# TensorE's attention loop over pairs of head groups, written out in full

### What is the reference?

```python
x = x + attn(layernorm(x))        # the part that the change touches
x = x + ffn(layernorm(x))         # routed experts: silu(gate) * up, then down
# attn, for each batch and head:
scores = einsum('bhqd,bhkd->bhqk', q, k) / sqrt(hd)
scores = where(causal, scores, neg)
out = einsum('bhqk,bhkd->bhqd', softmax(scores), v)
return out.transpose(0, 2, 1, 3).reshape(B, S, D) @ wo + bo
```

### What was edited?

In `attend`, the loop in TensorE's program is replaced by sixteen calls of `group` with constant arguments. What `group` issues, its order and the other engines' programs stay; the counts that TensorE waits for are constants in all groups, where the loop had them computed from the register `it`.

```diff
-            with pe.Fori(0, GROUPS // 2 - 1) as it:
-                for k in range(2):
-                    group(it * 2 + k, k, it)
-            group(GROUPS - 2, 0, GROUPS // 2 - 1)
-            group(GROUPS - 1, 1, GROUPS // 2 - 1, after=False)
+            for n in range(GROUPS):
+                group(n, n % 2, n // 2, after=n < GROUPS - 1)
```

### What does the profiler show before the change?

How to read it: one execution, slowest core, us unless ns; L and a number is a source line. 1 busy time by engine, 2 the same in 40 slices (tenths; PEclk the granted TensorE clock), 3 DMA queues, 4 the chain that set the end, 5 groups by cost and what they waited for, 6 DMA issues and landing times. The chain is left out here.

```text
span 3210.5 us, 61280 instructions
## 1 busy us (share of the span) xinstructions
PE 2916.3 (91%) x19520; PEld 1924.1 (60%) x19520; DVE 2471.1 (77%) x4286; ACT 1496.0 (47%) x1975; POOL 528.7 (16%) x684
## 2 busy tenths in 40 slices
PE   6865999998989999999899996899999999999999
PEld 5653444444444444444444443788888888888888
DVE  6867787887888878878788872777777777777776
ACT  2320666666666757666676675222222222222221
POOL 5650011110111111101111113311111111111100
PEclk9985999999999989999999997999999999999999
DMA  5884021111121112112111111200101001110000
GB/s 177 291 278 106 23 53 51 49 41 51 50 63 34 50 47 60 40 48 52 51 49 41 40 44 59 57 27 28 34 28 27 28 28 31 37 33 27 28 7 14
DMA packets 186190, 183.15 MB, mean 57 GB/s; under 512 B 32176, under 2 KB 131888, under 8 KB 185904
## 3 DMA queue, kind: packets, MB, share of 16 engines
q1 hardware_dynamic: 185904, 179.29, 19.2%
HBM read 109.98 MB, written 69.21 MB: 56 GB/s over the span
## 5 line engine op out<-in xcount | busy, mean ns | idle before, releaser
L840 DVE TENSOR_REDUCE at_part<-at_psm 128x1 f32<-128x512 f32 (+5 forms) x1584 | 1353.2, 887 | 294.4 <-PE at_psm L901 219.3
L773 ACT ACTIVATE at_probs<-at_pss 128x1024 f32<-128x1024 f32 (+3 forms) x1280 | 1079.7, 895 | 521.0 <-PE at_pss L885 515.8
L901 PE MATMUL at_psm<-at_k,at_q 48*128 48x512 f32 (+2 forms) x3584 | 803.0, 373 | 163.7 <-DVE at_part L840 105.6
L901 PEld LDWEIGHTS at_psm<-at_k,at_q 48*128 48x128 f32 x3584 | 453.3, 192 | 744.9 <-DVE at_part L840 579.5
L970 PE MATMUL at_pso<-at_probs,at_v 128*32 128x512 f32 (+3 forms) x5120 | 617.5, 555 | 0.3 <-POOL at_probs L731 0.2
L885 PE MATMUL at_pss<-at_q,at_k 50*128 50x512 f32 (+3 forms) x2560 | 601.8, 405 | 4.7 <-ACT at_probs L773 4.0
L1188 ACT ACTIVATE fe_silu<-fe_psg 128x512 f32<-128x512 f32 x256 | 153.1, 598 | 894.3 <-PE fe_psu L1411 894.0
L1411 PE MATMUL fe_psg<-fe_x2s,fe_w_ex 128*128 128x512 f32 x1536 | 405.1, 398 | 20.2 <-DVE fe_h_f L1298 11.1
L1411 PE MATMUL fe_psu<-fe_x2s,fe_w_ex 128*128 128x512 f32 x1536 | 402.2, 396 | 0.0
L1423 PE MATMUL fe_psd<-fe_w_ex,fe_h 128*128 128x256 f32 x3072 | 393.3, 284 | 0.7 <-DVE fe_x L1312 0.7
L1423 PEld LDWEIGHTS fe_psd<-fe_w_ex,fe_h 128*128 128x128 f32 x3072 | 382.8, 191 | 9.3 <-DVE fe_h L1304 0.9
(11 more groups left out here) (117 smaller groups left out, 1706.4 us busy)
## 6 DMA issues: line engine op xcount, KB each, us to landing
v_all<-pr_v SPq DMA_DIRECT2D x64, 256.0 KB, 4.2
at_q<-q_hi SPq DMA_DIRECT2D x256, 64.0 KB, 2.3
at_k<-k_hi SPq DMA_DIRECT2D x256, 64.0 KB, 2.3
at_v<-v_all SPq DMA_DIRECT2D x64, 256.0 KB, 3.7
pr_x<-in_L_attn_x_dram SPq DMA_DIRECT2D x16, 512.0 KB, 4.4
q_hi<-pr_qk_h SPq DMA_DIRECT2D x16, 512.0 KB, 2.8
q_lo<-pr_qk_l SPq DMA_DIRECT2D x16, 512.0 KB, 3.8
k_hi<-pr_qk_h SPq DMA_DIRECT2D x16, 512.0 KB, 4.6
```

Source lines behind the costliest of these rows:

```text
L773: act.activation(probs[u % RING][:, 2 * half:2 * half + 2, first:], ps_s[half][:, :, first:], ACT.Exp, scale=HD ** -0.5).then_inc(exp_read ...
L840: dve.tensor_reduce(out, values, AX_X, ALU.max).then_inc(reduced, 1)
L901: ins = pe.matmul(ps_m[:, bank, first:first + many * P], q_st[k][stack, h // 2, query:query + P], k_st[k][stack, h // 2, key:key + many * ...
```

### What were the times without the change?

| | |
|---|---|
| time, median of 3 runs | 3242.81 us (3210.21 to 3273.4) |
| profiled execution | 3212.23 us, span 3210.5 us |
| TensorE busy | 2916.3 us (91%) |
| VectorE busy | 2471.1 us (77%) |
| ScalarE busy | 1496.0 us (47%) |
| GpSimd busy | 528.7 us (16%) |
| mean granted TensorE clock | 0.96 |

### What did the forecast say?

TensorE was taken to set the pace in attention; removing six pauses of about 8 us saves about 48 us, giving about 3165 us from 3212 or 3195 from 3243; 3182 us was forecast, 8 chances in 10 between 3140 and 3225.

### Did it help?

Change in run time: -1.5%.

The changed kernel takes 3192.8 us, the median of 20 runs (3167.56 to 3252.36); the kernel before takes 3240.13 us, also of 20 (3208.07 to 3277.95). The ratio is 0.985, with a 95% interval of 0.982 to 0.988. The profiled execution after took 3196.11 us, its span is 3194.4 us, and its mean granted clock 0.961. Runs of either kernel lie some per cent apart with the granted clock, and the ratio leaves out those that lie over 1.5% above the fastest of the same kernel, six of the 20 after. Two profiles alone therefore don't show the whole difference.

The account below looks back on a forecast made before the run.

Parts of the forecast that it names:

- The pause costs more than its length: TensorE at a way back in attention: 3.25 us idle plus about 5 us of full-speed work lost, about 8 us.
- the sum: All six ways back of TensorE's attention loop removed: 6 x 8, about 48 us saved.
- VectorE gives back little: In attention, TensorE's idle time before matmuls for VectorE may grow and give back a few of the 48 us.
- Constants in place of registers free nothing that shows: In TensorE's attention program, waits on constants instead of registers free nothing that shows.
- The strongest way to the other side: Written-out attention stands at 15 group changes: nine more at 8 us, 72 us, about 3315 us; over 2% slower had 0.05.

### Why was the prediction right?

**The main cause.** The time went into six pauses of TensorE, one at each way back of its loop, and into the lower clock behind them. The waits of the profile held 20.3 us of idle time in six pieces that no engine ended; written out, the loop has none, and the kernel takes 0.985 (0.982 to 0.988) of its time before, 47 us of 3240 between the medians. A separate measurement gives the same size: with the loop written out and pauses of 3.1 us put back by a plain wait at all 15 changes of group, the kernel took 3327.87 us in place of 3192.8, so 9.0 us a pause. Six of these are 54 us, an estimate, where 39 to 58 us were measured (the interval on 3240).

**The pause costs more than its length.** The forecast had 3.25 us of idle time and about 5 us of lost clock, 8 us in all; with the pauses put back, 3.1 and 5.9 were measured. The profile of before agrees at all six ways back. Here are the stretches of the one with the smallest loss and part of the one with the largest (busy us of TensorE's matmuls, its weight loads, VectorE, ScalarE and GpSimd, then granted clock, DMA share, GB/s):

```profile
945.00:950.00 5.00, 2.77 (x15) 1.23 (x15) 1.92 (x2) 1.77 (x3) 0.00 (x0) 0.74 0.30 81
950.00:955.00 5.00, 4.25 (x31) 1.72 (x24) 3.23 (x4) 2.21 (x3) 0.00 (x0) 0.92 0.30 75
...
1150.00:1155.00 5.00, 1.44 (x13) 0.96 (x14) 1.55 (x4) 1.63 (x3) 0.00 (x0) 0.72 0.47 114
1155.00:1160.00 5.00, 5.00 (x20) 1.72 (x18) 3.05 (x4) 2.70 (x3) 0.00 (x0) 0.50 0.29 71
...
1175.00:1180.00 5.00, 5.00 (x26) 2.92 (x26) 2.19 (x4) 1.97 (x3) 0.00 (x0) 0.55 0.03 7
```

The missing share of the clock times the stretch comes to 5.1, 6.8, 1.7, 13.7, 1.7 and 5.1 us at the six, 5.7 us on average. The one way back from which the forecast took its 5 us could as well have shown 2 or 14.

**How much of the clock comes back** is shown less well. At an equal clock of 0.961, on a line through all runs that have their clock on record, the kernel before took 3213.9 us (13 runs) and the changed one 3192.5 (20 runs): 21 us apart, about the idle time of 20.3. The means over 20 runs each, 3240.9 and 3199.7 us, lie 41 us apart. That leaves about 20 us for the clock, where the sum had six times 5, or 30. This part is a difference and not a measurement: the clocks of those 20 runs of the kernel before aren't on record, and in the runs that have them the mean rises from 0.955 (13 runs) to only 0.958 (20 runs of the changed kernel). That the sum's 48 us met the 47 between the medians so closely is in part luck; the number forecast, 3182 us, took them off a time between 3212 and 3243, and the median of 20 runs before is 3240.13.

**What the forecast left out** is that the clock also falls at waits of half a microsecond, which the change leaves in place. In the profile after, it fell at 1638 us, at a wait of 0.50 us for VectorE, and stood at 0.50 from 1640 to 1650 us while TensorE was busy throughout. The losses over 340 to 1900 us, by stretches of five microseconds, come to about 38 us before, 34 of them at the six ways back, and to about 44 us after, all of it at such waits. This pair alone would say that nothing of the clock came back. The sum held as a mean over runs, not in each of them.

**VectorE gives back little,** as forecast: the wait for it grew from 75.8 to 79.8 us.

**Constants in place of registers free nothing that shows.** Seven loops of one turn, with every count still computed, had no pause and took 3190.8 us at the clock of 0.961 (a line through 4 runs), where the written-out loop took 3192.5 (20 runs). The rates agree: at full clock the loop made 1181 matmuls in 160 us, 7.38 in a microsecond, and the written-out code 1480 in 200 us, 7.40.

**The strongest way to the other side didn't come.** It was that written-out code would stand at each of its 15 changes of group, for about 3315 us. It stands at none. The price was right nevertheless: the 15 pauses put back gave 3327.87 us.

**What the pause is.** With the loop kept and its closing branch announced at the head of each turn, the six pauses went and the kernel took 3198.71 us (ratio 0.9909, 0.9874 to 0.9945); a single pause of 4.28 us appeared one unit behind the loop's way out, where there had been none. With seven loops of one turn, whose branch is never taken back, there was no pause either. The reading that fits all three is that TensorE stands for code at the place to which it goes on, when that isn't the one prepared for; the arrival of the code itself was not timed. The trace agrees: the code moved by one instruction queue fell from 185 packets (3.03 MB) to 165 (2.70 MB) with the loop written out, and what data moved stayed at 179.29 MB. With the branch announced it was 180 packets, so moving the code isn't what costs, as long as it comes ahead of its use. The Trainium skill, "Advanced Engine Details and Errata", section "ISA Cache", gives TensorE 128 KB for instructions in lines of 16 KB; the packets here are of that size (3.03 MB / 185 = 16.4 KB). Its section "Control Flow Timing" has about 108 ns for a compare-and-branch; the six ways back here stood for 20.3 us, 3.4 us each, and the measurement decides.

What stays open is why the clock falls at some waits of half a microsecond and not at most others, of which the changed kernel has some 180 of at most 0.8 us; no kernel was made for that.

### What carries over to other kernels?

In the profile, look for idle times of the pace-setting engine that are put down to "issue", about equal in length and as many as a loop has ways back: the long loop here paid there. Writing it out took all of that idle time away, and announcing its branch 16.0 of 20.3 us. On TensorE price such a pause with the clock that falls at it, about 9 us for 3.1 us here, and read that from five-microsecond stretches around several of them, since one alone can show 2 or 14 us of lost clock. Judge a change of this size by many runs and by runs at an equal clock, as two profiles can share a clock by chance.

### What was not expected?

- The way out of the announced loop costs a pause of 4.28 us that the plain loop didn't have. In this one instance an announced branch that wasn't taken cost about as much as a taken one that wasn't announced, 3.2 to 3.6 us.
- The half clock lasts for unequal times behind equal pauses: with the pauses put back, the clock was already back to 0.75 in the third stretch of five microseconds behind the pause at 993 us, and still 0.50 there behind the one at 767 us, where it lasted until about 810 us.
- TensorE's clock falls to the lower of its two levels, 1.2 GHz, at a wait of only 0.50 us (at 1638 us after), in a stretch in which it was busy for 4.31 of 5 us, and it stays there until 1655 us although the engine is then 100% busy.
